# Output stores moved behind the last row store, and combining started seven tiles into the second expert phase

### What is the reference?

```python
def body(y, eb):
    We_e, be_e, g_e = eb
    return (y + g_e[:, None] * (xf @ We_e + be_e), None)
...
x = x + _L0_xattn_ref(_layernorm(x, axis=-1), ctx_1024, ctx_1024, ...)
x = x + _L0_ffn_ref(_layernorm(x, axis=-1), ...)          # x: [4, 512, 256] float32
```

### What does the change do?

Combining starts at tile 50 instead of 47, one combine a tile as before, so that 20 instead of 23 of the first phase's 24 combines stand in the loop. No output store stands in the loop any more: all sixteen follow the last row store on SyncE's queue, in the order of the token tiles, each behind its two combines.

```diff
-    T_COMBINE = START[1] + 4
+    T_COMBINE = START[1] + 7
...
                 store_rows(n)
                 if n + ROWS_IN < ALL:
                     load_rows(n + ROWS_IN)
-                if n - T_COMBINE - 2 in range(0, PAIRS_IN * len(PHASES[0]), TOP_K):
-                    store_out((n - T_COMBINE - 2) // TOP_K)
-            for t in range(len(range(T_COMBINE + 2, min(ALL, T_COMBINE + 2 + PAIRS_IN * len(PHASES[0])), TOP_K)), NT):
+            for t in range(NT):
                 store_out(t)
             sp.wait_ge(out_stored, 16 * NT)
```

### Where does the old version spend its time?

One profiled execution on the slowest core, in us unless ns is written; L12 is line 12 of the kernel. 1 busy time (PEld: TensorE's weight loads), 2 busy tenths in 40 slices (PEclk: granted clock), 3 DMA queues, 4 the chain that ended last, 5 costly groups with the idle time before them and its releaser, 6 DMA issues.

```text
span 636.6 us, 9654 instructions
## 1 busy us (share of the span) xinstructions
PE 550.9 (87%) x3106; PEld 282.1 (44%) x3106; DVE 445.2 (70%) x774; ACT 371.8 (58%) x544; POOL 109.4 (17%) x130
## 2 busy tenths in 40 slices
PE   6887564999999999899999999999989989897960
PEld 5766441333333333333334333433434467675740
DVE  3887657788988887886787988888832543833542
ACT  3655350677777777676776778777777525232210
POOL 1000000100000321300001224000153500404724
PEclk9999955699999999898899999999999999999895
DMA  6799799325743653934449576330003455668973
GB/s 198 263 333 372 159 333 172 64 42 96 134 68 76 126 80 105 183 64 122 76 114 250 87 211 167 55 48 9 4 24 129 165 157 174 216 209 239 280 246 108
DMA packets 79394, 94.83 MB, mean 149 GB/s; under 512 B 18660, under 2 KB 62836, under 8 KB 79220
## 3 DMA queue, kind: packets, MB, share of 16 engines
q1 hardware_dynamic: 69364, 79.43, 49.7%
q0 software_dynamic: 3072, 8.39, 4.5%
q10 hardware_dynamic: 6912, 6.42, 3.1%
HBM read 53.71 MB, written 38.03 MB: 144 GB/s over the span
## 4 chain that ended last, share of the span: by engine, by line
PE 46%; DVE 12%; ACT 10%; DMA 7%; issue 6%; POOL 3%; SPq 1%; DVEq 1%; ACTq 0%; POOLq 0%
PE psum L1428 12%; PE psum L1418 12%; DVE max_part L1057 10%; PE psum L1500 7%; ACT probs L1004 6%; PE psum L1389 6%; DMA ys<-probs 3%; PE psum L1445 3%; DMA v_stack<-v_parts 2%; DMA q_stack<-ys,back_at 2%; PE psum L1407 2%; PE psum L1486 1%; ACT o_raw L938 1%; POOL x_norm L784 1%; DMA q_stack<-max_rows 1%
## 5 line engine op out<-in xcount | busy, mean ns | idle before, releaser
L1057 DVE TENSOR_REDUCE max_part<-psum 128x2 f32<-128x1024 f32 x242 | 280.0, 1219 | 58.9 <-PE psum L1389 58.7
L1004 ACT ACTIVATE probs<-psum 128x1024 f32<-128x1024 f32 (+1 forms) x320 | 259.3, 851 | 105.3 <-PE psum L1418 98.8
L1418 PE MATMUL psum<-q_stack,k_stack 50*128 50x512 f32 x512 | 151.6, 486 | 9.9 <-ACT probs L1004 5.0
L1428 PE MATMUL psum<-probs,v_stack 128*17 128x512 f32 x1024 | 139.1, 617 | 0.0
L1389 PE MATMUL psum<-k_stack,q_stack 48*128 48x512 f32 x484 | 114.0, 447 | 23.3 <-PEq L117 9.0
L1418 PEld LDWEIGHTS psum<-q_stack,k_stack 50*128 50x128 f32 x512 | 62.0, 190 | 149.1 <-ACT probs L1004 97.2
L1500 PE MATMUL psum<-we_t,probs 128*128 x280 | 78.1, 403 | 13.4 <-DVE probs L1269 9.5
L1389 PEld LDWEIGHTS psum<-k_stack,q_stack 48*128 48x128 f32 x484 | 61.1, 199 | 54.0 <-DVE max_part L1057 35.8
L979 ACT ACTIVATE probs<-psum 128x256 f32<-128x256 f32 x70 | 26.5, 383 | 72.3 <-PE psum L1486 72.3
L1269 DVE TENSOR_TENSOR probs<-psum,k_stack 128x256 f32<-128x256 f32 x70 | 29.4, 424 | 46.6 <-PE psum L1500 33.3
L1500 PEld LDWEIGHTS psum<-we_t,probs 128*128 128x128 f32 x280 | 49.2, 196 | 25.6 <-issue 20.5
(11 more groups left out here) (140 smaller groups left out, 416.1 us busy)
## 6 DMA issues: line engine op xcount, KB each, us to landing
k_stack<-k_parts SPq DMA_DIRECT2D x96, 128.0 KB, 4.8
q_stack<-xs SPq DMA_DIRECT2D x70, 128.0 KB, 2.5
ys<-probs SPq DMA_DIRECT2D x70, 128.0 KB, 2.3
k_parts<-stage SPq DMA_DIRECT2D x16, 512.0 KB, 7.4
q_stack<-q_parts SPq DMA_DIRECT2D x96, 64.0 KB, 4.0
we_t<-in_L_ffn_We_dram SPq DMA_DIRECT2D x20, 256.0 KB, 6.7
xs<-zeros SPq DMA_DIRECT2D x2, 2560.0 KB, 11.9
v_parts<-v_stage SPq DMA_DIRECT2D x8, 544.0 KB, 8.9
```

The costliest lines, as they stand in the source:

```text
L1004: nc.scalar.activation(probs[:, uu % 2, at:at + n, :], psum[:, bank:bank + n, :], ACT.Exp, scale=SCALE).then_inc(exp_done, 1)
L1057: nc.vector.tensor_reduce(max_part[:, group % 2, 2 * h:2 * h + 2, t, half:half + 1], psum[:, bank:bank + 2, :], AX_X, ALU.max).then_inc(sc ...
L1418: last = nc.tensor.matmul(psum[:, KEYED + m - at if n == 2 else SINGLE, :], k_stack[rows, g, h, st * P:(st + 1) * P], q_stack[rows, g, h, ...
L1428: last = nc.tensor.matmul(psum[32 * j:32 * j + VW, OUTB, :], v_stack[:, g, st, j * VW:(j + 1) * VW], probs[:, uu % 2, GH * s + j, :], star ...
```

### How long did it take before?

| | before |
|---|---|
| median of three runs | 635.73 us |
| profiled execution's own time | 638.29 us |
| its span | 636.6 us |
| mean granted TensorE clock | 0.937 |
| TensorE busy | 550.9 us (87%) |
| VectorE busy | 445.2 us (70%) |
| GpSimd busy | 109.4 us (17%) |
| from 585 us on, VectorE's bias addition waited for row stores to land | 7.8 us, 8 times |
| from 585 us on, GpSimd's gather waited for a row store | 10.8 us, once |

### What was predicted before the run?

The prediction took the second phase's expert loop as one chain of VectorE, row stores and loads, and gathers, with GpSimd's gather pace setting the tail. Sum: -4 - 3 + 1 = -6 us, giving 630.0 us, between 625.5 and 634.5.

### Did it help?

New time over old: 0.9929, so faster.

With the change the kernel took 632.03 us, the median of 20 runs (628.0 to 636.66), against 635.61 us before (20 runs, 631.91 to 642.1). The ratio is 0.9929, with a 95% interval of 0.9908 to 0.9951: 4.5 us faster by the ratio, 3.1 to 5.8 us by its interval. Single runs of either kernel spread over some 10 us, so one pair of profiles shows where time can go, and the ratio what it is worth. Ratios leave disturbed executions out, medians don't, so the two can differ by some tenths of a per cent. The profiled execution took 632.84 us, its span is 631.1 us (636.6 before), its mean granted TensorE clock 0.941.

What follows compares the result with a forecast made beforehand.

Steps and rivals of the forecast that it cites:

- -4 for the late start: Expert loop, two first combines: starting three tiles later gives back 4 of the 4.85 us VectorE stands idle for gathers.
- -3 for the output stores taken out of the loop: Loop, DMA engines nearly full: eleven output stores, 1.44 MB, 4.6 to 5.2 us of traffic; 3 us counted as gain.
- +1 for a slower tail: Tail after the last row store: twelve first-phase stores start beside the eight gathers and slow them, charged 1 us.
- row stores would land sooner: Loop: without the output stores' traffic, the row stores VectorE waits for land sooner; part of the 3 us gain.
- GpSimd's pace of 1.25 us a gather: Tail: GpSimd issues eight gathers, one each 1.25 us; this pace, not traffic, sets the tail's length.
- the twelfth store had landed: Tail: the twelve first-phase stores, started beside the gathers, should be through before the last gather.
- the strongest way to the other side: Tail: twelve stores queued ahead delay each of eight gathers 1 us or more, loop regains only part: 638.5 us; slower 0.10.
- the three further combines behind the loop: Behind the loop: three more combines, 0.48 us each, fall in GpSimd's wait for the last row store and cost nothing.

### Why was the prediction right, and where its steps missed?

The kernel became 0.7% faster (ratio 0.9929, interval 0.9908 to 0.9951; median 632.03 us). The prediction said 630.0 us, within 625.5 to 634.5, and faster with a chance of 0.75, from the sum -4 for the late start, -3 for the output stores taken out of the loop, and +1 for a slower tail. Direction and range were right; each of the three terms was off, and one rested on a mechanism that the runs don't bear out. Some of the nearness is luck: the two gains together were put some 2 us too high, and the 1 us charged to the tail, which did not come, took back part of it.

**The cause of the gain.** It has two halves of about the same size. Starting to combine three tiles later, with the output stores left between the row stores (nine in the loop instead of eleven), gave a ratio of 0.9961 (0.9925 to 0.9997), 2.5 us. Moving the output stores behind the last row store, with the early start kept, gave 0.9961 (0.9928 to 0.9994), 2.5 us. Together they gave the 4.5 us of the change. With six buffers instead of four for the rows that VectorE fills and SyncE stores, steps of about the same size came out again: 1.0001 for the kernel before, 0.9955 with the late start, 0.9923 with both. Each single step has an interval of 2 us or more to either side; that they came out alike in both sets is what bears them.

**The late start: mechanism right, size too large.** I counted 4 of the 4.85 us that VectorE stood idle before the two first combines; the late start measured 2.5 us, and 2.9 us in the kernels with six buffers. The idle time is indeed gone. Two reasons for the smaller size can be read from the waits, and neither was measured apart. One profile's idle time need not be that of every execution: with the early start kept and only the stores moved, the two first combines waited 1.55 and 0.58 us. And the loop behind them has other limits, so that a tile that comes earlier meets the next one: in the changed kernel VectorE waited 1.95 us for a row store between the first two combines.

What I had not read, though it stood in the trace of before, is that the idle time also cost TensorE its clock. TensorE in windows of 2 us (busy us, granted clock, DMA share, GB/s), the kernel before:

```profile
584.00:586.00 2.00, 0.30 (x1) 1.00 1.03 354
586.00:588.00 2.00, 1.04 (x6) 0.83 0.90 260
588.00:590.00 2.00, 1.32 (x3) 0.50 0.65 205
590.00:592.00 2.00, 2.00 (x7) 0.50 0.95 246
592.00:594.00 2.00, 2.00 (x8) 0.50 0.96 254
594.00:596.00 2.00, 2.00 (x12) 0.96 0.85 228
```

and the changed kernel:

```profile
584.00:586.00 2.00, 2.00 (x11) 1.00 1.00 328
586.00:588.00 2.00, 1.95 (x11) 1.00 0.87 276
588.00:590.00 2.00, 0.63 (x3) 1.00 0.89 260
590.00:592.00 2.00, 2.00 (x13) 1.00 1.02 347
```

In the kernel before TensorE was busy 0.30 and 1.04 us of two windows, and then ran at 0.50, the lower level of 1.2 GHz, for over 6 us; an expert's four matmuls took these times there, and the last row is back at 2.4 GHz:

```profile
588.68 2.07 PE L1500 MATMUL psum<-we_t,probs 128*128 x4 [1.64 <-DVE probs L1269]
590.97 1.91 PE L1500 MATMUL psum<-we_t,probs 128*128 x4
593.10 1.55 PE L1500 MATMUL psum<-we_t,probs 128*128 x4
594.71 1.03 PE L1500 MATMUL psum<-we_t,probs 128*128 x4
```

The first three took 5.5 us, 2.4 us more than three times 1.03. The kernel before with six buffers shows the same fall at the same place (0.50 from 586 to 588 us); neither the changed kernel nor the late start alone shows it there. The Trainium skill, page "Advanced Engine Details and Errata", section "Clock Domains", says that TensorE's clock on trn2 is gated to 1.2 GHz when it idles and may also be lowered by the power limiter. By the idle windows ahead of the fall the trace agrees with the first. Still, a fall isn't bound to the early start: with the first phase's output stores left out, it came after a wait of 3.2 us for a row store, and with the stores behind and the early start kept there was none in the profile. Nor does every idle window bring one: with the late start alone TensorE was busy 0.28 us of the window from 600 to 602 us, and the clock stayed at 1.00. How much of the 2.5 us is the clock was not measured apart.

**The output stores: right in sign, not borne out in mechanism.** I took 3 us for their bytes, 1.44 MB in a stretch in which the DMA engines are at a share of 0.97, and said that row stores would land sooner. They did not. Issues between 590 and 608 us (count, KB each, median us to landing, of those whose landing the trace holds), before and then after:

```profile
ys<-probs SPq DMA_DIRECT2D x12, 128.0 KB, 3.6
```

```profile
ys<-probs SPq DMA_DIRECT2D x14, 128.0 KB, 4.2
```

VectorE's waits for row stores from 581 to 620 us came to 7.8 us before and 7.5 us after, and the DMA share from 590 to 608 us was 0.96 and 0.97. And with eight of the stores kept in the loop but issued on ScalarE's queue, the kernel had the ratio of the whole change, 0.993 (0.9894 to 0.9967). The cost, 2.0 to 2.5 us where I took 3 (0.9961 with the late start alone against 0.9929 with both, and 0.9961 with the stores moved alone), therefore seems to come from their going through SyncE's queue, between the row stores and the row loads of the tiles. That is the reading that fits, not one that is shown: the interval of the run on ScalarE's queue overlaps that of the late start alone. The row store was issued 0.70 us after the end of its bias addition with the late start alone, 0.36 us after it in the whole change. With four buffers VectorE waited 11.8 us for row stores in the late start alone; with six it was TensorE that waited for row loads, and the time stayed about the same (0.9955). The delay by itself doesn't order the kernels, though: with both halves and six buffers it was 0.87 us at a ratio of 0.9923.

The Trainium skill, page "DMA: Bandwidth & Descriptors", section "Queues, rings and completion order", says that SyncE and ScalarE each own a row of rings on the same 16 DMA engines, that each ring is consumed in order, and that a DMA engine takes turns between the rings it has work for. By that an output store in SyncE's ring stands before the next row's transfer, and one in ScalarE's ring shares with it. That the move to ScalarE's queue kept the gain, and that 327 GB/s were moved there against 306 with all stores in SyncE's, agrees with it. No trace here shows the order of single packets.

**Open.** Whether a store costs by the issue time that it takes on SyncE or by the bytes that it puts into that one queue isn't settled. With stores of one row of 1 KB added to the whole change in nine places of the queue the ratio was 0.9937 (0.9901 to 0.9973) and the delay stayed at 0.36 us; in twenty places it was 0.9932 (0.9895 to 0.9969), with a delay of 0.97 us in its one profile. Neither shows a cost of the issue time, which leaves the bytes in that queue as the likelier cause, but an interval of 2.3 us to either side doesn't exclude one.

**The tail: 1 us charged, none measured.** The prediction said that GpSimd's pace of 1.25 us a gather sets the tail and still charged 1 us for gathers slowed by twelve more stores. From the last bias addition to the end it took 18.2 us before and 18.1 us after, and 18.1 us with the twelve stores left out altogether. GpSimd's pace did set the tail; the twelve stores slowed gathers but not the last one, and so cost nothing. From issue to landing the tail's gathers took 2.8 to 5.2 us after the change and 2.7 to 3.0 us with the twelve stores left out; the last took 2.8 us, as the twelfth store had landed (at 623.8 us) before the last gather was issued (at 624.63), which the prediction had foreseen. So the strongest way to the other side, each gather delayed by 1 us or more, came about for some of the gathers and cost nothing: the last was still issued 8.76 us after the first (615.87 to 624.63), 8.76 us before as well. That the three further combines behind the loop cost nothing held too: they were done at 615.78, and the first gather started 2.88 us behind the last bias addition, where it had been 2.89 us with the kernel before.

### What carries over to other kernels?

In a queue that feeds a loop, try a transfer that nobody waits for soon behind the loop or on another engine's queue, even where the DMA engines are full: here either gave about 2 us. Look at who waits for that queue, not only at the DMA share. Start consuming what another queue fetches late enough that the first wait is short, and check the granted clock just behind such a wait: a stall before matmuls can be paid twice. More buffers can take away one wait and leave the time as it was, as another wait takes its place; the kernel before was at 1.0001 with two more.

### What did the runs show of the hardware?

Output stores beside gathers slowed the landing of single gathers, to 5.2 us from 2.9 us, but not the pace at which GpSimd issued them, 1.25 us, nor the last one: sixteen stores were issued from 613.80 us on, in a tail in which the DMA share was 0.70 from 610 to 620 us. And more was moved through SyncE's and ScalarE's queues together than through SyncE's alone in the loaded stretch, at 327 against 306 GB/s, in one profile each.
